# A second place for slice b, rotations fetched at the start of a turn, and unit 1c taken native

## What was changed

Slice b has two places in `x0_spread`, one for even tiles and one for odd, and is loaded two tiles ahead. In a turn SyncE first fetches the rotations of the tile after the next, once 0b is formed, then slices a, c, d, e and last b, then writes the rows of tile t+3. Unit 1c is NATIVE instead of OWN, so that its high part on ScalarE and its low part on VectorE are gone and the split weights of layer 1 have 8 chunks instead of 12. The buffers `ctx_sb` and `wt1c_sb` lie where `x0_rot` and `x0_spread` lay, and are loaded when the last slices have been.

```diff
--- before.py
+++ after.py
@@ -38,15 +38,17 @@
 
 UNITS = {
     "0a": (OWN, 0, 3), "0b": (NATIVE, 3, C0),
-    "1a": (NATIVE, 12, 16), "1b": (POOL, 0, 4), "1c": (OWN, 8, 12), "1d": (POOL, 4, 8),
+    "1a": (NATIVE, 12, 16), "1b": (POOL, 0, 4), "1c": (NATIVE, 8, 12), "1d": (POOL, 4, 8),
     "1e": (NATIVE, 16, C1 - 1), "1s": (STACKED, C1 - 1, C1),
     "2a": (NATIVE, 12, 16), "2b": (POOL, 0, 4), "2c": (NATIVE, 8, 12), "2d": (POOL, 4, 8),
     "2e": (NATIVE, 16, C1 - 1), "2s": (STACKED, C1 - 1, C1),
 }
-SPLIT = [3, 12, 8]
+SPLIT = [3, 8, 8]
+
 
 
 SPREAD = {"b": (0, 4), "a": (12, 16), "c": (8, 12), "d": (4, 8), "e": (16, C1)}
+EVEN_B = C1
 SLICE = {"1a": "b", "1b": "a", "1c": "c", "1d": "d", "1e": "e",
          "2a": "a", "2b": "b", "2c": "c", "2d": "d", "2e": "e"}
 
@@ -58,11 +60,11 @@
 FORMED = (["0a", "0b", "1a", "1b", "1c", "1d", "1e"],
           ["0a", "0b", "2b", "2a", "2c", "2d", "1a", "1b", "2e", "1c", "1d", "1e"],
           ["2b", "2a", "2d", "2c", "2e"])
-HIGHS = (["0a", "1b", "1c", "1d", "1s"],
-         ["0a", "2b", "2d", "1b", "2s", "1c", "1d", "1s"],
+HIGHS = (["0a", "1b", "1d", "1s"],
+         ["0a", "2b", "2d", "1b", "2s", "1d", "1s"],
          ["2b", "2d", "2s"])
-OWN_LOWS = (["0a", "1c", "1s"],
-            ["0a", "2s", "1c", "1s"],
+OWN_LOWS = (["0a", "1s"],
+            ["0a", "2s", "1s"],
             ["2s"])
 POOL_LOWS = (["1b", "1d"],
              ["2b", "2d", "1b", "1d"],
@@ -155,9 +157,7 @@
         b1_sb = sb("b1_sb", [P, 1])
         b2_sb = sb("b2_sb", [P, 1])
         z = sb("z", [P, 2, BATCH])
-        ctx_sb = sb("ctx_sb", [3 * CTX, BATCH])
         wt1_sb = sb("wt1_sb", [P, 2, H1])
-        wt1c_sb = sb("wt1c_sb", [3 * CTX, H1])
         wt2_sb = sb("wt2_sb", [P, M1, H2])
         wt3_sb = sb("wt3_sb", [P, M2])
         bt1_sb = sb("bt1_sb", [P, M1])
@@ -176,7 +176,7 @@
             x0_rot = passing.enter_context(
                 nc.sbuf_tensor("x0_rot", [GP, C0, TILE], F32))
             x0_spread = passing.enter_context(
-                nc.sbuf_tensor("x0_spread", [P, C1, TILE], F32))
+                nc.sbuf_tensor("x0_spread", [P, C1 + UNIT, TILE], F32))
 
 
         z_hi = sb("z_hi", [P, 2, BATCH], F32R)
@@ -188,6 +188,9 @@
         h1_lo0 = sb("h1_lo0", [P, M1, BANK], F32R)
         h1 = sb("h1", [P, M1, BANK])
         h1_lo1 = sb("h1_lo1", [P, M1, BANK], F32R)
+
+        ctx_sb = sb("ctx_sb", [3 * CTX, BATCH])
+        wt1c_sb = sb("wt1c_sb", [3 * CTX, H1])
         h1_hi, h1_lo = (h1_hi0, h1_hi1), (h1_lo0, h1_lo1)
 
         own_hi_flat = own_hi[:, :, :].rearrange("p u n -> p (u n)")
@@ -222,6 +225,7 @@
         x0_written = [sem("x0_written_" + half) for half in ("even", "odd")]
         rep_loaded = sem("rep_loaded")
         rep_ready = sem("rep_ready")
+        rows_in_hbm = sem("rows_in_hbm")
         rot_loaded = {unit: sem("rot_loaded_" + unit) for unit in ("0a", "0b")}
         spread_loaded = {letter: sem("spread_loaded_" + letter) for letter in SPREAD}
         w0_loaded = sem("w0_loaded")
@@ -382,8 +386,9 @@
                                  x0_rows(t, c * TILE, [[TILE, FIELDS], [C0 * TILE, GROUPS], [1, (end - c) * TILE]])
                                  ).then_inc(rot_loaded[unit], 16)
 
-            def load_spread(t, letter):
+            def load_spread(t, letter, half):
                 c, end = SPREAD[letter]
+                shift = EVEN_B - c if letter == "b" and half == 0 else 0
                 if end == C1:
 
                     end -= 1
@@ -391,47 +396,54 @@
                                  ).then_inc(spread_loaded[letter], 16)
 
                 for rows, field in ((MIDDLE, c), (slice(0, P // 4), C1 + c), (slice(3 * P // 4, P), C1 + c)):
-                    sp.dma_start(x0_spread[rows, c:end, :],
+                    sp.dma_start(x0_spread[rows, c + shift:end + shift, :],
                                  x0_rows(t, field * TILE, [[0, rows.stop - rows.start], [1, (end - c) * TILE]])
                                  ).then_inc(spread_loaded[letter], 16)
 
-            def reload_spread(t, letter):
-
+            def reload_spread(t, letter, half):
+
+                ahead = 2 if letter == "b" else 1
                 sp.wait_ge(prod_ready, count(FORMED, t, "2" + letter))
-                load_spread(t + 1, letter)
-
-
-            def reload_rotations(tile, half):
+                load_spread(t + ahead, letter, (half + ahead) % 2)
+
+            def reload_rotations(tile, half, turn):
                 sp.wait_ge(x0_written[half], 8 * WRITES * (tile - half + 2))
+                sp.sem_inc(rows_in_hbm, 1)
+                sp.wait_ge(prod_ready, count(FORMED, turn, "0b"))
                 load_rotations(tile)
 
             write_x0(0, 0)
             sp.wait_ge(x0_written[0], 16 * WRITES)
             load_rotations(0)
             for letter in SPREAD:
-                load_spread(0, letter)
+                load_spread(0, letter, 0)
             write_x0(1, 1)
-            for i in range(3):
-                sp.dma_start(ctx_sb[CTX * i:CTX * (i + 1)], ctx_t).then_inc(top_loaded, 16)
-                sp.dma_start(wt1c_sb[CTX * i:CTX * (i + 1)], wt1[2 * P:, :]).then_inc(top_loaded, 16)
             for dst, src in ((wt1_sb[:], wt1[0:2 * P, :].rearrange("(c p) n -> p c n", p=P)),
                              (wt2_sb[:], wt2.rearrange("(c p) n -> p c n", p=P)),
                              (wt3_sb[:], wt3), (bt1_sb[:], bt1), (bt2_sb[:], bt2)):
                 sp.dma_start(dst, src).then_inc(top_loaded, 16)
-            sp.wait_ge(prod_ready, count(FORMED, START, "0b"))
-            reload_rotations(1, 1)
-
-            def reload(t, half):
-                write_x0(t + 2, half)
-                for letter in SPREAD:
-                    reload_spread(t, letter)
-                reload_rotations(t + 2, half)
-
-            with sp.Fori(0, TILES - 3, 2) as t:
-                for half in range(2):
-                    reload(t + half, half)
-            for letter in SPREAD:
-                reload_spread(TILES - 2, letter)
+            reload_rotations(1, 1, START)
+            sp.wait_ge(x0_written[1], 16 * WRITES)
+            load_spread(1, "b", 1)
+            write_x0(2, 0)
+
+            def reload(t, half, write=True):
+                reload_rotations(t + 2, half, t)
+                for letter in "acdeb":
+                    reload_spread(t, letter, half)
+                if write:
+                    write_x0(t + 3, 1 - half)
+
+            with sp.Fori(0, TILES - 5, 2) as t:
+                reload(t, 0)
+                reload(t + 1, 1)
+            reload(TILES - 4, 0)
+            reload(TILES - 3, 1, write=False)
+            for letter in "acde":
+                reload_spread(TILES - 2, letter, 0)
+            for i in range(3):
+                sp.dma_start(ctx_sb[CTX * i:CTX * (i + 1)], ctx_t).then_inc(top_loaded, 16)
+                sp.dma_start(wt1c_sb[CTX * i:CTX * (i + 1)], wt1[2 * P:, :]).then_inc(top_loaded, 16)
 
             sp.wait_ge(y_ready, NH)
             sp.dma_start(out.rearrange("(h b) a -> a h b", h=NH), y).then_inc(out_written, 16)
@@ -514,19 +526,20 @@
                     products(t, unit, C0_ROWS, chunks_of(x0_rot), same(rep_ps))
                 low_parts(t, "0a", GP)
 
-            def form(t, tile, unit, x, half=None):
+
+            def form(t, tile, unit, x, place=None, half=None):
 
                 letter = SLICE[unit]
                 if x is x1:
                     dve.wait_ge(spread_loaded[letter], (64 if letter == "e" else 48) * (tile + 1))
-                shift = SPREAD[letter][0] - UNITS[unit][1]
+                shift = (EVEN_B if letter == "b" and place == 0 else SPREAD[letter][0]) - UNITS[unit][1]
                 products(t, unit, C1_ROWS, lambda rows, c, m: x0_spread[0:rows, c + shift:c + shift + m, :],
                          same(x), half)
 
-            def form_first(t, tile):
+            def form_first(t, tile, place):
 
                 form(t, tile, "2a", x2, half=0)
-                form(t, tile, "2b", x2)
+                form(t, tile, "2b", x2, place)
                 form(t, tile, "2a", x2, half=1)
 
             def sum_dims(z_out, src):
@@ -544,30 +557,34 @@
             layer0(START, 0)
             dve.wait_ge(x1_ready, 2)
             for unit in ("1a", "1b", "1c", "1d"):
-                form(START, 0, unit, x1)
-            low_parts(START, "1c")
+                form(START, 0, unit, x1, 0)
             form(START, 0, "1e", x1)
             stacked_low_parts(START, "1s")
 
             dve.wait_ge(pool_lo_ready, 1)
-            with dve.Fori(0, TILES - 1) as t:
+            def turn(t, half):
                 layer0(t, t + 1)
                 dve.wait_ge(x2_ready, 2 * (t + 1))
-                form_first(t, t)
+                form_first(t, t, half)
                 form(t, t, "2c", x2)
                 form(t, t, "2d", x2)
                 sum01(t)
                 dve.wait_ge(x1_ready, 2 * (t + 2))
-                form(t, t + 1, "1a", x1)
```

(13 more changed lines are left out.)

## The program it belongs to

```python
e = jnp.stack([tbl_f[ids[:, f]] for f in range(39)], axis=1)   # (1024, 39, 16)
x0 = xk = e
for idx, (W, b) in enumerate(params):                           # 3 layers, 128 outputs each
    z = relu(jnp.einsum('bhd,bkd,hks->bsd', x0, xk, W) + b[None, :, None])
    if idx != 2:
        xk = z[:, :64, :]; direct.append(z[:, 64:, :])
    else:
        direct.append(z)
z = jnp.sum(jnp.concatenate(direct, axis=1), axis=-1)
h = jnp.concatenate([z, dense_ctx], axis=1)
h = relu(h @ W_top1 + b_top1); h = relu(h @ W_top2 + b_top2); y = h @ W_top3
```

## The kernel as it stood

| | before |
|---|---|
| median of 3 runs | 1295.58 us (1295.34 to 1296.25) |
| the profiled execution | 1301.74 us, span 1299.9 us |
| TensorE matmul busy | 1229.8 us, 95% |
| VectorE busy | 1074.2 us, 83% |
| GpSimd busy | 974.2 us, 75% |
| ScalarE busy | 625.3 us, 48% |
| DMA | 240.74 MB, mean 185 GB/s |

### Its profile

How to read it: one execution, slowest core, us unless ns; L and a number is a source line. 1 busy time by engine, 2 the same in 40 slices (tenths; PEclk the granted TensorE clock), 3 DMA queues, 4 the chain that set the end, 5 groups by cost and what they waited for, 6 DMA issues and landing times.

```text
span 1299.9 us, 13930 instructions
## 1 busy us (share of the span) xinstructions
PE 1229.8 (95%) x3892; PEld 727.0 (56%) x3892; DVE 1074.2 (83%) x630; ACT 625.3 (48%) x610; POOL 974.2 (75%) x484
## 2 busy tenths in 40 slices
PE   2769999999999999999999999999999999999999
PEld 1436555555556555556565555555555555655655
DVE  1659889888888988898889888888888888898882
ACT  1325445445545544455554445454544544554473
POOL 6278887787888887887888777798787778874440
PEclk9879999999999999999999999999999999999999
DMA  7946787666678766666787666678666667876610
GB/s 177 225 109 189 207 225 197 184 172 185 182 215 226 208 189 190 182 191 178 222 226 200 185 176 184 174 215 225 200 188 181 172 191 204 226 212 184 184 29 1
DMA packets 70222, 240.74 MB, mean 185 GB/s; under 512 B 16891, under 2 KB 33819, under 8 KB 50086
## 3 DMA queue, kind: packets, MB, share of 16 engines
q1 hardware_dynamic: 59974, 238.01, 65.3%
q0 software_dynamic: 10240, 2.64, 2.3%
HBM read 236.71 MB, written 3.87 MB: 185 GB/s over the span
## 4 chain that ended last, share of the span: by engine, by line
DMA 32%; issue 19%; PE 18%; DVE 12%; SPq 11%; POOL 5%; ACT 1%; DVEq 0%; ACTq 0%; POOLq 0%
DMA x_rot<-x_rows 17%; DMA x_spread<-x_rows 15%; DVE prod L485 11%; SPq L394 8%; PE ps L648 7%; POOL pool_lo L279 3%; POOL gathered L293 3%; PE ps L653 2%; PE ps L655 2%; PE ps L654 2%; DVE own_lo L493 2%; SPq L381 1%; SPq L377 1%; SPq L390 1%; PE ps L638 0%
## 5 line engine op out<-in xcount | busy, mean ns | idle before, releaser
L485 DVE TENSOR_TENSOR prod<-x_spread,ps 128x2048 f32<-128x2048 f32 (+1 forms) x352 | 719.5, 2089 | 102.3 <-DMA x_spread<-x_rows 66.3
L279 POOL TENSOR_TENSOR pool_lo<-prod,pool_hi 128x2048 fp32r<-128x2048 f32 x128 | 585.9, 4577 | 202.7 <-ACT pool_hi L749 202.1
L648 PE MATMUL ps<-prod,w_sb 128*128 128x512 f32 (+1 forms) x1408 | 640.1, 599 | 28.9 <-DVE prod L485 28.5
L648 PEld LDWEIGHTS ps<-prod,w_sb 128*128 128x128 f32 (+1 forms) x1408 | 265.0, 191 | 315.9 <-issue 262.8
L749 ACT ACTIVATE pool_hi<-prod 128x2048 fp32r<-128x2048 f32 x128 | 245.1, 1915 | 374.0 <-DVE prod L485 373.8
L293 POOL DMA_INDIRECT gathered<-table,rows_sb x320 | 338.6, 1058 | 84.9 <-issue 76.8
L653 PE MATMUL ps<-pool_lo,w_hi 128*128 128x512 f32 x512 | 235.3, 460 | 11.6 <-POOL pool_lo L279 11.6
L655 PE MATMUL ps<-pool_hi,w_hi 128*128 128x512 f32 x512 | 201.4, 393 | 0.0
L654 PE MATMUL ps<-pool_hi,w_lo 128*128 128x512 f32 x512 | 200.8, 392 | 0.0
L485 DVE TENSOR_TENSOR prod<-x_rot,ps 117x1536 f32<-117x1536 f32 x64 | 128.7, 2020 | 57.6 <-DMA x_rot<-x_rows 51.8
L749 ACT ACTIVATE own_hi<-prod 117x1536 fp32r<-117x1536 f32 x64 | 108.9, 1701 | 108.5 <-DVE prod L485 108.5
(11 more groups left out here) (57 smaller groups left out, 509.9 us busy)
## 6 DMA issues: line engine op xcount, KB each, us to landing
x_spread<-x_rows SPq DMA_DIRECT2D x288, 256.0 KB, 8.7
x_spread<-x_rows SPq DMA_DIRECT2D x128, 512.0 KB, 8.0
x_rot<-x_rows SPq DMA_DIRECT2D x32, 936.0 KB
x_rot<-x_rows SPq DMA_DIRECT2D x32, 702.0 KB
x_spread<-x_rows SPq DMA_DIRECT2D x32, 384.0 KB
x_spread<-x_rows SPq DMA_DIRECT2D x64, 192.0 KB
x_rep<-x_rows SPq DMA_DIRECT2D x32, 234.0 KB
gathered<-table,rows_sb POOLq DMA_INDIRECT x320, 2.9
```

The source lines that it names most:

```text
L279: nc.gpsimd.tensor_tensor(pool_lo[:, i, 0:end - first, :], prod[:, slot(t, unit), 0:end - first, :], pool_hi[:, i, 0:end - first, :].bitca ...
L485: last = nc.vector.tensor_tensor(prod[0:rows, slot(t, unit), c - first:c - first + m, :], left(rows, c, m), right(rows, c, m), ALU.mult)
L648: mm = nc.tensor.matmul(out_ps, w_native[rows, c - native_first, :], prod[rows, slot(t, unit), c - first, :], start=begin, stop=finish)
```

## On the chip

The edit cost 5.9% of the run time.

The changed kernel takes 1376.05 us (median of 4 runs, 1364.97 to 1385.88), the kernel before 1295.91 us beside it. The ratio is 1.0594, 95% interval 1.0535 to 1.0654. The forecast was 1287 us, range 1276 to 1297.

What follows compares the result with a forecast made beforehand. TensorE was taken to bound the turn of about 37 us, only just: 0.9 less 0.66 is 0.24 us a turn, 7.5 us over 31 turns, with small extras about 9 us, giving 1287 us, range 1276 to 1297.

Steps and rivals of the forecast that it cites:

- one stall of about 0.9 us: TensorE's wait, once a turn after the stacked unit, for layer 0's second product: 0.7 us seen plus some 0.16 us hidden.
- the native unit 1c costs TensorE 0.66 us a turn: On TensorE, four native chunks take 3.43 us where the split unit took 2.77 us, so 0.66 us more a turn.
- neither arrives last: Rotations fetched a whole turn ahead and slice b's second place keep both from landing last, removing TensorE's stall of 0.9 us.
- should not reach TensorE: VectorE's remaining waits, perhaps a new one for slice e before 1e, were to leave TensorE undelayed, given some 5 us slack.
- the slack of about 5 us: On VectorE, losing the 2.28 us low part of 1c was to leave some 5 us of slack in a turn.
- The rival that was named: TensorE pays 0.66 us in full, half the stall stays, turn grows 0.21 us: 1302 us; slower was given 0.16.
- half of the old stall kept: In the slower case, 0.45 us of TensorE's wait for layer 0's second product stays in each turn.
- two chains behind the end of layer 1: ReLU, 2b's product, high part, and GpSimd's 4.6 us low part, put only some 0.4 us ahead of TensorE, replace the stall.

## Review

### Why the prediction was wrong

**What was right.** The forecast said that one stall of about 0.9 us in a turn of 37.5 us comes from rotations that land late, that fetching them early removes it, and that the native unit 1c costs TensorE 0.66 us a turn. VectorE's wait for the rotations fell from 51.8 to 26.7 us, all of it now in the first 120 us. With the old order of requests and only 1c native (and the new memory layout), the shortest turns went from 36.6 to 37.2 us and the kernel took 1303.13 us, 0.8% over the kernel before (interval 0.55 to 1.09%).

**The step that failed.** The forecast took the early rotations as free: it said of the rotations and slice b that "neither arrives last", and of VectorE's remaining waits that they "should not reach TensorE". They did: TensorE's idle time before its native matmuls rose from 28.9 to 60.0 us. It counted the engines' time and never the DMA queue's. The rotations are 1872 KB that nobody needs before the next turn; the slices a, c, d and e, 4096 KB, are needed in this one and are requested behind them. Before, the slices ran first at about 281 GB/s and the rotations followed when VectorE was busy with the end of the turn, so only 1 to 1.6 us of them showed as a wait. After, every slice landed late, VectorE's waits for slices grew by 171 us (66.3 to 237.3 us), 5.3 us a turn, and the slack of about 5 us that the forecast had counted for VectorE was spent.

The trace of the kernel before had shown the queue already. Its chain of work from 600 to 680 us, each piece followed back to what released it, goes through landings for more than half of the time:

```profile
by line: DMA x_rot<-x_rows 39.9%; issue 18.1%; DMA x_spread<-x_rows 17.0%; DVE prod L485 12.2%; SPq L394 10.5%; SPq L381 2.4%; SPq L377 2.4%; DVE own_lo L493 2.3%; SPq L390 1.1%; DVEq L470 0.2%; DVEq L475 0.2%; DVEq L555 0.1%; SPq L400 0.1%
```

So the loop through the queue was there before the change, with 0b waiting for the rotations in most turns, and a turn took 37.6 us in the mean where TensorE's own work took 36.6 (the shortest turns). Whatever lands later in that loop could lengthen a turn almost at once.

**The main cause, shown.** The place of the rotations in the queue: requested ahead of slices a, c, d and e they cost some 5% of the kernel's time. With the rotations requested behind slice e, and the second place for b and the native 1c kept, the kernel took 1303.63 us instead of 1376.05: a ratio to the kernel before of 1.0100 instead of 1.0594. With unit 1c split again and the rotations left in front it still took 1376.08 us. With b back in one place and the rotations in front it took 1489.86 us. The turn became a loop through the queue: 0b formed, rotations, a, c, d, e landed (32.0 us), 1e and the next layer 0 formed and the next request made (8.7 us), together the 40.7 us of a turn in the trace. The second part stayed the same when the first changed: from the start of 1e to the end of the next 0b VectorE took 8.47 us in the mean in the changed kernel, in the one that waits for the rotations (turn 39.1 us) and in the one with one place for b (43.9 us).

**Two parts of the cost.** One is the bytes in front. The other is that the queue itself became slower: 8 KB packets took 565 ns in the mean instead of 450, with all 16 DMA engines occupied (217 GB/s against 281 GB/s in the middle of the slices). The amount does not explain it, since both kernels move the same 240.74 MB; it hangs on what is queued with them. Nor is it the depth of the queue: of the packets that ran while 1.5 to 2 MB were requested and had not landed, those of 8 KB took 410 ns before and 576 ns after. When SyncE waited until the rotations had landed before it asked for slice a, the packets were back at 461 ns, the stretch ran at 287 GB/s, and the kernel took 1348.22 us, although the wait itself only delays. The ratio to the kernel before fell from 1.0594 to 1.0427, which is 1.7% of 1296 us or 22 us of the 77 us that the first ratio stands for; the slower packets cost at least that, since the wait itself takes time too. From 1.0427 to the 1.0100 of the kernel with the rotations behind slice e it is another 42 us, which go with the rotations' standing in front at all, the wait's own cost among them.

**Why packets behind the rotations are slow is not settled.** The Trainium skill ("DMA: Bandwidth & Descriptors", section "Why a DMA increments its semaphore by 16 and not by 1") says that a copy is spread over the largest number of engines, at most 16, that divides the slowest dimension of both sides. For the rotations these are 117 partitions and 39 rows, so 13 engines; a slice's 64 or 32 partitions give 16. The trace agrees: in the kernel with the wait, where the rotations run alone (634 to 638 us), SyncE's queue occupied 80.9% of the 16 engines, and 13 of 16 are 81%; four microseconds of slices showed 105.4%. Both kinds of packets got longer when they stood in the queue together. Taking a turn's packets in the order in which they started: with the rotations and then b requested behind e, slices a, c and d took 439 to 473 ns a packet and the larger rotation 553, against 408 in the kernel before, where nothing stood behind it; with a requested ahead of the rotations, a took 440 ns and c and d behind them 520 to 524. Whether it is the uneven 13 engines that do this, or something else in the mixture, was only argued; no run changed the rotations' shape. The Trainium skill ("SBUF — State Buffer", section "SBUF: two separate sides") says that compute instructions cannot slow a DMA. The run with the wait agrees as far as it goes: beside the same engine work, in much the same part of the turn, packets were fast (461 ns).

**The wait that is longest is not the one that counts.** VectorE's longest wait was that for slice a, 4 us. With a requested ahead of the rotations that wait went away and the kernel took 1505.87 us. The rotations and everything behind them then started only when 2a had been formed, about 9 us after 0b, while the queue was empty. I had put this run at 1365 to 1410 us: I let the queue start 6 us later and charged almost none of it, though the loop goes through the queue. The turn grew by 4.2 us.

**The rival that was named** (the native unit paid in full, half of the old stall kept, 1302 us) has nearly the number of the two kernels without early rotations: 1303.13 us with the old order of requests, 1303.63 us with the rotations behind slice e. That agreement is of the number alone and in part luck: it rests on two chains behind the end of layer 1 that no run singled out, and in both kernels VectorE's wait for the rotations was not halved but grew (58.4 and 111.7 us against 51.8). It missed the order of the requests too.

### What to carry to other kernels

A request that is moved earlier is moved ahead of others: list what is queued behind it, when each of these is needed, and add up bytes by the rate that the trace shows, before calling it prefetch. Where a queue and an engine release each other once a turn, add the two times to get the turn, and look for the last landing in that loop instead of the longest wait. In this kernel a transfer for the next turn belonged behind those of this one, and the second place for b gained only where its load would have stood in that loop.

### What the runs showed of the hardware

The same 8 KB packets took 447 to 461 ns when the slices began on an empty queue, and 554 to 571 ns in the three kernels in which they were queued directly behind the rotations. From the packet records, with the mean of turns 4 to 28:

```
kernel                                   mean turn us   8 KB packet, mean ns
before                                       37.6              450
old order, 1c native                         37.7              447
rotations behind e, two places for b         37.8              484
rotations first, then a wait for them        39.1              461
changed kernel                               40.6              565
changed kernel, 1c split                     39.9              554
changed kernel, one place for b              43.9              571
slice a, then the rotations                  44.8              495
```

TensorE's clock fell for a few microseconds when a late slice left it idle. In the kernel with the wait for the rotations (columns: stretch, length, busy time of TensorE, its weight loads, VectorE, ScalarE, GpSimd, granted clock, DMA share, GB/s):

```profile
650.00:654.00 4.00, 2.03 (x8) 1.04 (x7) 4.00 (x3) 2.90 (x3) 1.14 (x1) 1.00 1.03 285
654.00:658.00 4.00, 4.00 (x7) 1.46 (x5) 3.94 (x3) 0.24 (x1) 3.86 (x2) 0.57 0.96 253
```

After four microseconds in which it was busy for 2.03 it was granted 0.57 of the full 2.4 GHz, that is 1.2 GHz for 3.4 us of the stretch. Over the whole span the granted clock was 0.989 in the changed kernel and 0.925 in the slowest run, where slice a was requested first, so part of that run's time may be the clock's; no run held the clock.
